# A new order for the first five tiles of a transformer layer: more tiles of x in flight, Wv loaded earlier, values deferred

**Profile.** How to read it: one execution, slowest core, us unless ns; L and a number is a source line. 1 busy time by engine, 2 the same in 40 slices (tenths; PEclk the granted TensorE clock), 3 DMA queues, 4 the chain that set the end, 5 groups by cost and what they waited for, 6 DMA issues and landing times.

```text
span 767.8 us, 12807 instructions; the slowest of 8 cores (764.3 to 767.8 us)
## 1 busy us (share of the span) xinstructions
PE 718.1 (94%) x4292; PEld 341.4 (44%) x4292; DVE 469.4 (61%) x734; ACT 277.1 (36%) x478; POOL 46.7 (6%) x44
## 2 busy tenths in 40 slices
PE   3489999998998989989999999999999999999996
PEld 1234444445555555434444444444444444444442
DVE  1579999768988887544256644165733265643457
ACT  3346766448788886333100233000233000332000
POOL 1023223120000000000000000000000000000000
PEclk9889999999999999999999999999999999999999
DMA  9699987377789959999311200112200022100021
GB/s 153 116 172 217 186 164 142 69 118 145 172 178 203 239 173 181 230 197 202 96 55 68 90 8 1 55 68 73 79 0 1 1 84 81 56 1 1 15 96 55
DMA packets 62913, 81.46 MB, mean 106 GB/s; under 512 B 36737, under 2 KB 41217, under 8 KB 61826
## 3 DMA queue, kind: packets, MB, share of 16 engines
q1 hardware_dynamic: 52226, 57.58, 26.3%
q0 software_dynamic: 10624, 23.07, 21.7%
HBM read 75.39 MB, written 19.92 MB: 124 GB/s over the span
## 4 chain that ended last, share of the span: by engine, by line
PE 80%; DVE 7%; issue 4%; ACT 4%; DMA 3%; DVEq 0%; ACTq 0%; SPq 0%; POOLq 0%
PE ps L662 29%; PE ps L686 27%; PE ps L511 7%; PE ps L524 6%; PE ps L710 4%; ACT e L1066 3%; DMA wg_sb<-wgT 2%; PE psT L485 2%; DVE cnt L953 1%; PE ps L630 1%; DMA xa<-xin 1%; DVE pvT L904 1%; DVE x L891 1%; PE ps L537 1%; PE ps L540 1%
## 5 line engine op out<-in xcount | busy, mean ns | idle before, releaser
L1072 ACT ACTIVATE frb<-ps 128x512 f32<-128x512 f32 x128 | 76.4, 597 | 314.1 <-PE ps L662 300.2
L876 DVE TENSOR_TENSOR hA<-frb 128x512 bf16<-128x512 f32 x96 | 64.8, 690 | 79.7 <-ACT frb L1072 79.7
L953 DVE SCALAR_TENSOR_TENSOR cnt<-ps,cnt 128x512 bf16<-128x512 f32 x128 | 88.5, 692 | 15.8 <-DVE cnt L948 5.3
L686 PE MATMUL ps<-wpB,hA 128*128 128x512 bf16 x384 | 85.7, 379 | 0.0
L948 DVE TENSOR_SCALAR cnt<-ps 128x512 bf16<-128x512 f32 x32 | 22.0, 687 | 93.9 <-PE ps L686 93.9
L524 PE MATMUL ps<-wg_sb,xnT 128*128 128x512 bf16 x256 | 62.6, 401 | 6.8 <-ACT xnT L993 5.1
L662 PE MATMUL ps<-xT2a,wfcB 128*128 128x512 bf16 x256 | 66.6, 383 | 0.0
L662 PE MATMUL ps<-xT2a,wfcA 128*128 128x512 bf16 x256 | 66.6, 383 | 0.0
L662 PE MATMUL ps<-xT2b,wfcB 128*128 128x512 bf16 x256 | 65.7, 379 | 0.0
L662 PE MATMUL ps<-xT2b,wfcA 128*128 128x512 bf16 x256 | 65.7, 379 | 0.0
L1066 ACT ACTIVATE e<-ps 128x1024 bf16<-128x1024 f32 (+1 forms) x64 | 60.2, 994 | 6.5 <-PE ps L612 6.4
(11 more groups left out here) (97 smaller groups left out, 936.1 us busy)
## 6 DMA issues: line engine op xcount, KB each, us to landing
xa<-xin SPq DMA_DIRECT2D x16, 512.0 KB, 5.1
xr<-xin SPq DMA_DIRECT2D x16, 512.0 KB, 6.6
x2d<-x SPq DMA_DIRECT2D x16, 512.0 KB, 8.8
x2r<-x2d SPq DMA_DIRECT2D x16, 512.0 KB, 3.6
out<-ob SPq DMA_DIRECT2D x32, 256.0 KB, 2.0
wfcA<-wfcT POOLq DMA_DIRECT2D x4, 1024.0 KB, 12.1
wfcB<-wfcT POOLq DMA_DIRECT2D x4, 1024.0 KB, 12.3
xtd<-xt SPq DMA_DIRECT2D x12, 256.0 KB, 9.7
```

The source lines that it names most:

```text
L686: mm = te.matmul(bank(y0 + nh), hid(f)[:, 128 * tti:128 * tti + 128], wproj(f, nh), start=(f == 0), stop=(f == NF - 1))
L876: ve.tensor_tensor(hid(f), frb[F % 3][:], frb[F % 3][:], ALU.mult).then_inc(s_h, 1)
L953: op = ve.scalar_tensor_tensor(cnt[(n + k) % 2][:], y, TH[k], cnt[(n + k - 1) % 2][:], ALU.is_gt, ALU.add)
L1072: sc.activation(frb[F % 3][:], bank(FB[F % 4]), AF.Relu).then_inc(s_r, 1)
```

**Timings so far.**

- three runs: 769.51, 768.53, 897.68 us; median 769.51
- profiled execution: 769.27 us; span of the slowest core 767.8 us (cores 764.3 to 767.8)
- TensorE (PE) busy: 718.1 us, 94% of the span
- VectorE (DVE) busy: 469.4 us, 61%
- ScalarE (ACT) busy: 277.1 us, 36%
- mean granted TensorE clock: 0.989 of full speed on the slowest core
- chain that ended last: PE 80%, DVE 7%, ACT 4%, issue 4%, DMA 3%

**Reference program.**

```python
x = x + attn(layernorm(x))     # x: 8 sequences of 2048 x 1024
x = x + ffn(layernorm(x))
def attn(x):                   # 16 heads of 64, window of 128 back
    g = x @ Wg.T + bg          # "genes"
    v = x @ Wv.T + bv          # "values"
    corr = g_i . g_j / (|g_i| |g_j| + 1e-8), masked to the window, then (corr + 1) / 2
    denom = mean over j of corr + 0.5
    fitness = 1 / (denom * sum over rows of 1 / denom)
    return softmax(corr * fitness inside the window) @ v @ Wo.T + bo
def ffn(x):
    y = relu(x @ W_fc.T) ** 2 @ W_proj.T
    return a count of spikes of y in 5 steps / 5
```

**Change tried.**

- Tiles 2 to 5 of x get buffers `xe` of their own in space that is used later for other things. Tile 2 is loaded when the first half of Wg has landed, tile 3 when the second has; tiles 4 to 7 follow when tile 2, 3, 4 and 5 have been normalized.
- The first half of Wv is loaded as soon as Wg has landed, the second behind the band and tiles 3 and 4 of x. The chunks of Wo start one tile later.
- TensorE, VectorE and ScalarE get a written-out order for the first five tiles: the genes of three tiles come ahead of the first window but one, and the first values behind the genes of tile 3.
- The values are counted in halves: those of tiles 0 to 3 with the first half of Wv, then with the second, then tile by tile. They alternate between banks 4 and 5. `V_BEHIND` says how many halves stand behind each tile: 24 in all in the stage, as before.

```diff
     bo_sb = at("bo_sb", o + 2 * (3 * BLK + 8192 + 2048), 1024, F32)
+    xe = [at(f"xe{i}", o + 2 * 3 * BLK + 4 * KB * i, 1024, F32) for i in range(4)]
...
@@ -265,21 +268,39 @@
         ap = tensor[:].rearrange("p (a k) -> p a k", a=2)
         return ap[:, :, 128:512] if u < 8 else ap
+    def x_tile(t):
+        return xe[t - 2] if 2 <= t < 6 else xa[t % 2]
+    def wait_x(engine, t):
+        if 2 <= t < 6:
+            engine.wait_ge(s_xe[t - 2], 16)
+        else:
+            engine.wait_ge(s_x[t % 2], 16 * (t // 2 + 1 if t < 2 else t // 2 - 1))
     def gene_bank(t, nh):
-        return 1 if (t, nh) == (1, 0) else 2 + nh
+        return (1, 4)[nh] if t == 1 else 2 + nh
     def gene_count(t, nh):
         return {(0, 0): 1, (1, 0): 2, (0, 1): 3}.get((t, nh), 2 * t + nh + 1)
-    def value_bank(v):
-        return 4 if v < NT - 3 else 0
+    V_ORDER = [(v, 0) for v in range(4)] + [(v, 1) for v in range(4)] + \
+        [(v, nh) for v in range(4, NT - 3) for nh in range(2)]
+    V_BEHIND = [0, 0, 0, 2, 3, 2, 1, 2, 2, 1, 2, 2, 1, 2, 2, 2]
+    V_UNTIL = [sum(V_BEHIND[:t + 1]) for t in range(NT)]
     def values_at(t):
-        if t < 10:
-            return [(v, nh) for v, nh in ((t - 4, 1), (t - 3, 0)) if v >= 0]
-        return [(6, 1)] if t == 10 else [(t - 4, 0), (t - 4, 1)]
+        return range(V_UNTIL[t] - V_BEHIND[t], V_UNTIL[t])
+    def v_done(v):
+        return V_ORDER.index((v, 1)) + 1
+    def value_bank(i):
+        return 4 + i % 2
     def wait_turned(engine, t, second):
...
@@ -317,15 +338,24 @@
         sp.dma_start(out=onesf_sb[:], in_=onesf[:]).then_inc(s_bg, 16)
         sp.dma_start(out=xa[1][:], in_=xin[128:256, :]).then_inc(s_x[1], 16)
+        sp.wait_ge(s_wg[0], 16)
+        sp.dma_start(out=xe[0][:], in_=xin[256:384, :]).then_inc(s_xe[0], 16)
+        sp.dma_start(out=band_sb[:, 0:256], in_=band[:, 0:256]).then_inc(s_bd, 16)
         sp.wait_ge(s_wg[1], 16)
-        sp.wait_ge(s_xn, 1)
-        sp.dma_start(out=xa[0][:], in_=xin[256:384, :]).then_inc(s_x[0], 16)
-        sp.dma_start(out=band_sb[:, 0:256], in_=band[:, 0:256]).then_inc(s_bd, 16)
-        for t in range(1, NT + 2):
-            if t + 2 < NT:
-                sp.wait_ge(s_xn, t + 1)
-                sp.dma_start(out=xa[t % 2][:], in_=xin[128 * (t + 2):128 * (t + 3), :]
-                             ).then_inc(s_x[t % 2], 16)
+        sp.dma_start(out=xe[1][:], in_=xin[384:512, :]).then_inc(s_xe[1], 16)
+        def load_x(t):
+            sp.wait_ge(s_xn, t - 1)
+            sp.dma_start(out=x_tile(t)[:], in_=xin[128 * t:128 * (t + 1), :]
+                         ).then_inc(s_xe[t - 2] if t < 6 else s_x[t % 2], 16)
+        load_x(4)
+        for t in range(2, NT + 2):
+            if t < 5:
+                load_x(t + 3)
+            elif 5 < t < NT - 2:
+                load_x(t + 2)
             if t == 6:
                 sp.dma_start(out=band_sb[:, 256:1024], in_=band[:, 256:1024]).then_inc(s_cst, 16)
...
@@ -420,14 +450,12 @@
         for nh in range(2):
             load_cols(wg_sb, wgT, nh, s_wg[nh])
         gp.wait_ge(s_wg[1], 16)
+        load_cols(wv_sb, wvT, 0, s_wv[0])
         gp.wait_ge(s_bd, 16)
-        gp.wait_ge(s_x[0], 32)
-        gp.wait_ge(s_x[1], 32)
-        load_cols(wv_sb, wvT, 0, s_wv[0])
-        gp.wait_ge(s_x[0], 48)
+        wait_x(gp, 3)
+        wait_x(gp, 4)
         load_cols(wv_sb, wvT, 1, s_wv[1])
         def load_wfc(k):
             dst = wfcA[:, 4096 * k:4096 * (k + 1)] if k < 4 else wfcB[:, 4096 * (k - 4):4096 * (k - 3)]
...
@@ -492,34 +520,47 @@
                 te.wait_ge(s_xT, t)
             turn(psT[0], xn[t % 2]).then_inc(s_trx, 1)
-        def values(v, halves=(0, 1)):
-            for nh in halves:
-                if v == 0 and nh == 0:
-                    te.wait_ge(s_bb, 1)
-                elif 0 < v < NT - 3:
-                    te.wait_ge(s_vev, 2 * v - 1 + nh)
-                elif v == NT - 3 and nh == 0:
-                    te.wait_ge(s_cv, 2)
-                elif v == NT - 2:
-                    te.wait_ge(s_vev, 2 * NT - 5 + nh)
-                elif v == NT - 1:
-                    te.wait_ge(s_vh, nh + 1)
-                if v == 0:
-                    te.wait_ge(s_wv[nh], 16)
-                for k in range(NC):
-                    mm = te.matmul(bank(value_bank(v) + nh), xnT[v % NX][:, 128 * k:128 * k + 128],
-                                   wv_sb[:, 1024 * k + 512 * nh:1024 * k + 512 * nh + 512],
-                                   start=(k == 0), stop=(k == NC - 1))
-                mm.then_inc(s_Vh if v >= NT - 2 else s_V, 1)
+        def value_half(v, nh, at_bank):
+            for k in range(NC):
+                mm = te.matmul(bank(at_bank), xnT[v % NX][:, 128 * k:128 * k + 128],
+                               wv_sb[:, 1024 * k + 512 * nh:1024 * k + 512 * nh + 512],
+                               start=(k == 0), stop=(k == NC - 1))
+            return mm
+        def values(i):
+            v, nh = V_ORDER[i]
+            if v == 0:
+                te.wait_ge(s_wv[nh], 16)
+            if i == 0:
+                te.wait_ge(s_g, 4)
+            if i >= 2:
+                te.wait_ge(s_vev, i - 1)
+            value_half(v, nh, value_bank(i)).then_inc(s_V, 1)
+        def last_values(v, nh):
+            if v == NT - 3 and nh == 0:
+                te.wait_ge(s_cv, 2)
+            elif v == NT - 2:
+                te.wait_ge(s_vev, 2 * NT - 5 + nh)
+            elif v == NT - 1:
+                te.wait_ge(s_vh, nh + 1)
+            value_half(v, nh, nh).then_inc(s_Vh if v >= NT - 2 else s_V, 1)
         def genes(t, nh):
             if nh == 0:
...
@@ -562,29 +603,54 @@
             mm.then_inc(s_cm, 1)
         genes(0, 0)
         turn_x(1)
         genes(1, 0)
         genes(0, 1)
+        turn_x(2)
         genes(1, 1)
+        genes(2, 0)
+        genes(2, 1)
+        turn_x(3)
         window(0)
-        turn_x(2)
-        for t in range(2, NT):
+        genes(3, 0)
+        genes(3, 1)
+        values(0)
+        window(1)
+        turn_x(4)
+        values(1)
+        genes(4, 0)
+        genes(4, 1)
+        window(2)
+        values(2)
+        values(3)
+        turn_x(5)
+        values(4)
+        genes(5, 0)
+        genes(5, 1)
+        window(3)
+        turn_x(6)
+        for i in values_at(5):
+            values(i)
+        window(4)
+        for t in range(6, NT):
             genes(t, 0)
             genes(t, 1)
             if t + 1 < NT:
                 turn_x(t + 1)
             window(t - 1)
-            for v, nh in values_at(t):
-                values(v, (nh,))
+            for i in values_at(t):
+                values(i)
         constant_row(0)
         constant_row(1)
         window(NT - 1)
-        values(NT - 4)
+        values(2 * (NT - 4))
+        values(2 * (NT - 4) + 1)
         te.wait_ge(s_inv, NT)
         te.matmul(ps[:, 512 * 6:512 * 6 + 256], onesf_sb[:], inv_sb[:],
                   start=True, stop=True).then_inc(s_is, 1)
-        values(NT - 3, (0,))
+        last_values(NT - 3, 0)
         def score(u):
             g, p = u // 8, u % 8
...
@@ -767,6 +833,38 @@
         shift(0)
         stats(1)
         shift(1)
+        def added(t, nh):
+            ve.wait_ge(s_G, gene_count(t, nh))
+            if t >= 2:
+                ve.wait_ge(s_sq, t - 1)
...
@@ -775,51 +873,58 @@
                              ).then_inc(s_ge, 1)
         ve.wait_ge(s_bb, 1)
-        for t in range(NT + 1):
-            if t > 0 and t + 2 < NT:
+        added(0, 0)
+        stats(2)
+        added(1, 0)
+        shift(2)
+        added(0, 1)
+        stats(3)
+        added(1, 1)
+        shift(3)
+        lengths(0)
+        ve.wait_ge(s_bd, 16)
+        ve.tensor_scalar(bandm[:], band_sb[:, 0:256], 1.0 / (2 * T), None, ALU.mult
+                         ).then_inc(s_bs, 1)
+        unit_genes(0)
+        added(2, 0)
+        added(2, 1)
+        lengths(1)
+        stats(4)
+        products(0)
+        shift(4)
+        unit_genes(1)
+        added(3, 0)
+        added(3, 1)
+        lengths(2)
+        summed(0)
+        products(1)
+        unit_genes(2)
+        stats(5)
+        summed(1)
+        shift(5)
+        products(2)
+        lengths(3)
+        added(4, 0)
+        added(4, 1)
+        summed(2)
+        unit_genes(3)
+        for t in range(4, NT + 1):
+            if t + 2 < NT:
                 stats(t + 2)
-            if t == 1:
-                shift(2)
+            if 4 < t < NT:
+                added(t, 0)
+                added(t, 1)
+            if t + 2 < NT:
+                shift(t + 2)
+            products(t - 1)
             if t < NT:
-                for nh in range(2):
-                    ve.wait_ge(s_G, gene_count(t, nh))
-                    if t >= 2:
-                        ve.wait_ge(s_sq, t - 1)
-                    ve.tensor_tensor(g_sb[t % 2][:, 512 * nh:512 * nh + 512],
-                                     bank(gene_bank(t, nh)),
```

(166 more changed lines are left out.)

**Estimate beforehand.** TensorE was taken to set the pace behind the start, at 8.22 us a tile; at most about 15 us could be won (11.8 in waits, 2.9 by the clock), less 4 for new waits: 11 us less, 758.5 us, range 752 to 766.

**After the run.** The edit saved 0.63% of the run time.

The changed kernel took 764.38 us (median; 762.57 to 766.42) beside 770.58 us for the kernel before; the ratio is 0.9937, with a 95% interval of 0.9918 to 0.9956, so 3.4 to 6.3 us were won. One of the seven executions of the kernel before, 897.68 us, was in a slower state that some executions show; it is in the median, but the ratio leaves it out. The profiled execution took 764.38 us, with a span of 763.0 us on the slowest core.

What follows compares the result with a forecast made beforehand.

Steps and rivals of the forecast that it cites:

- That the start is where time can be won: At the start of the first stage TensorE loses 11.8 us in waits and 2.9 us by its clock, at most about 15.
- The lower clock: In TensorE's idle stretch, tile 2's two gene halves take 6.56 us where later ones take 3.62, losing 2.9 us more.
- 4 us for all new waits: In the first stage, 4 us of the 15 go to late transfers on shared DMA engines and VectorE's pace and fixed order.
- The way to no gain that was named: Early Wv lands tiles 3 and 4 some 5 us later, VectorE stalls, TensorE's clock drops: 769 us; no chance of its own.

**Why the prediction was right in kind and too high in size.**

The forecast was 758.5 us, 11 us less than before. Measured were 764.38 us beside 770.58, by the ratio 3.4 to 6.3 us less, inside the range of 752 to 766 us but near its upper end. The gain came from where it was looked for, but the waits that were left or came anew in the first stage took 8.9 us of TensorE's time and not the 4 us set aside for them. TensorE's idle time from its first genes to its first scores, by its timelines (us, mean of the 8 cores):

| | up to 8 us ahead of tile 6's genes | from there to tile 6's genes | from tile 6's genes to the first scores |
|---|---|---|---|
| kernel before | 12.8 | 0.1 | 0.0 |
| changed kernel | 4.1 | 2.8 | 2.0 |
| all loads set off as before | 8.0 | 2.8 | 2.0 |
| Wv alone set off as before | 7.2 | 2.8 | 2.0 |
| VectorE relieved from tile 5 on | 5.8 | 2.8 | 0.8 |
| VectorE relieved from tile 1 on | 4.1 | 2.1 | 0.8 |
| one swap in ScalarE's order | 4.6 | 1.9 | 3.6 |
| VectorE relieved from tile 1 on, two swaps | 5.7 | 1.2 | 1.8 |

All rows but the first are the changed kernel, with one thing more changed. Relieved means that two reductions of each tile take half of their columns, some 1 us less work for VectorE per tile; half of both sums is left out.

- **That the start is where time can be won: right.** The claim was that TensorE loses about 15 us between 20 and 60 us, 12 by waiting and 3 at its lower clock. In the changed kernel TensorE is busy for 17.7 of the 20 us from 30 to 50 us instead of 11.6 (slowest cores), its idle time from the first genes to about 59 us falls from 12.8 to 4.1 us, and its granted clock from 30 to 50 us is 1.00, where it had been 0.68 and 0.81 in the two stretches of 10 us. The win is kept: first scores 5.8 us earlier, cores done 5.5 us earlier. That is the cause of the gain: 4.0 us less idle time up to the first scores (12.9 to 8.9), and most of the other 2 us by the clock (an estimate from the same timelines: the genes of tile 2 alone took 5.9 us on the mean before and 3.6 us after, and 0.7 us of that were lost at another place, see below).
- **What makes it possible: early Wv, together with the order and early x.** With all loads set off as before and the new order kept, the kernel took 768.34 us (ratio to the kernel before 0.9984); with Wv alone set back, 769.19 us (1.0004), nothing left. The Wv products stand at a fixed place in TensorE's order, ahead of a window that VectorE needs. When the first half of Wv came late, TensorE waited 4.6 us on one core, dropped to a granted clock of 0.50, and VectorE lost 3.4 us behind it; a core of the same run that didn't wait for Wv had its first scores at 156.0 us, those that waited over 2.5 us at 162.3 us or later. So early x without early Wv wins nothing. x set back alone was not tried, nor the early loads with the old order: what early x adds, and what the early loads do without the new order, is not shown.
- **The lower clock.** In the run with late Wv the granted clock was 0.82, 0.50 (1.2 GHz), 0.82 and then 1.00 (2.4 GHz) in stretches of 4 us, while TensorE stood idle for 4.6 us and went back to work. That agrees with the Trainium skill, "TensorE: Matmul & The Clock Gate", Part 1: the lower rate is the default state, and activity releases it.
- **The step that failed: 4 us for all new waits.** The prediction took 4 us off the 15 for late transfers and for VectorE together. What was left up to 59 us is those 4 us already (4.1). Behind 59 us, where TensorE had hardly a gap before, another 4.8 us came, for which nothing was left in the sum. They are no late transfers: with all loads set back they were the same 4.8 us, and took back all the idle time that the new order alone had saved at the start (12.8 to 8.0 us). The prediction saw that VectorE, with 7.70 us a tile beside TensorE's 8.22, would cost some of the gain, but gave that no size of its own. TensorE's 8.22 us held two halves of values. The changed order has done seven halves by tile 5 where the old one had done five (the values come earlier in number, though the title calls them deferred), and three of the later tiles (6, 9 and 12) have only one, the old order one such tile. A tile with one half takes TensorE some 6.5 us (an estimate: 8.22 less the 1.7 us between the starts of two such groups of 8 matmuls), less than VectorE's 7.70. VectorE was 66.3 us busy of the 70 us from 60 to 130 us before, and 68.1 us after (slowest cores): it had little left to give.
- **How much of the 4.8 us is VectorE's work: about 2 us.** With the two reductions cut to half of their columns from tile 1 on, the late waits fell to 2.9 us and the kernel took 761.45 us (0.9903); with the cut from tile 5 on only, to 3.5 us and 763.66 us (0.992); the same cut in the kernel before changed nothing (1.0). Most of the waits behind tile 6's genes went (2.0 to 0.8 us), little of those ahead of them (2.8 to 2.1). VectorE's 68.1 of 70 us pointed the right way, but relieving it won less than half of the late waits back. The Trainium skill says in "Perfetto Trace Analysis", Identifying the Most-Contended Engine, that the engine with the highest occupancy should be optimized first, and that occupancy is a fair measure for VectorE; the trace agrees in part, with 1.9 of the 4.8 us.
- **The rest of it is not settled.** Swapping ScalarE's order alone (the transposed tile copied out ahead of the square root for the tile after it) moved a wait of 1.7 us onto VectorE's unit vectors (764.99 us, 0.9935; 5.4 us of late waits). With VectorE relieved from tile 1 on and ScalarE reordered in two places (that swap, and the inverse lengths of tile 3 earlier) 3.0 us of late waits were left, as many as with the relief alone (761.86 us, 0.9893). Each time other waits took the place of those that went. That the hand-over from engine to engine within a tile is the limit there is argued from this, not shown.
- **A smaller miss.** On five of the eight cores the second group of gene matmuls, right behind the first transposes, ran at the lower rate: 5.2 to 5.4 us for 16 where 3.6 us is the full rate. In the kernel before that was so on two cores (5.07 us). So on these cores some 1.7 us of what the clock gave back were lost again at another place, 0.7 us on the mean of all.
- **The way to no gain that was named** was that Wv, loaded early, makes tiles 3 and 4 of x late. On the slowest core VectorE waited only 0.26 us and 0.20 us for them, on the others up to 1.62 and 0.58 us, and it is a late Wv that takes the gain away.

**What to carry to other kernels.**

When work is pulled forward to fill an engine's idle start, add up what the other engines have left over the whole stage behind it, with the filler gone. Here VectorE was at 95% there (66.3 of 70 us), and 4.8 us of new waits came back behind a start that had won 8.7 us. In a fixed order a filler that waits for its own transfer stops everything behind it, so the load that feeds the first filler deserves as much care as the data of the chain that it fills: set off some 4 us later, it cost this kernel the whole gain.

**What the runs showed of the hardware that was not expected.**

The granted clock of the stretches doesn't show every lower rate. It reads 1.00 from 16 to 20 us in the changed kernel, but the first 8 gene matmuls, at 16.03 us, took 3.57 us, as those at 16.40 us did before; 8 such matmuls take 1.89 us later. Here the duration of a group of like matmuls was the surer sign.

With Wv alone set off as in the kernel before, its first half was issued at 27.1 to 28.7 us on the eight cores and landed 10.3 us later on one and 15.9 us later on another. The cores differed by up to 5.6 us in this one load, and the slowest core sets the time.
